# A relational graph pass that sums raw rows first and multiplies by the relation weights afterwards

### What does this kernel compute?

```python
hr = jnp.einsum('nd,rdo->rno', x, weight)          # 8 relations, 128x128 each
msg = hr[edge_type, src]
agg = jax.ops.segment_sum(msg, dst, num_segments=num_entities)
out = agg + x @ self_loop_weight + bias
return jax.nn.relu(out)
...
x = _layernorm(x + _L0_gnn_ref(...), axis=-1)
```

### Which lines change?

The table in HBM and its eight products per window are gone. GpSimd gathers fp32 rows of x itself, by source. TensorE sums a group's rows with an fp32 one-hot of 200 columns (8 relations x 25 destinations) in place of 25; ScalarE copies the 200 sums from PSUM; once per turn eight fp32 products with the relation weights, 100 columns each, turn the sums of four groups into 100 columns that VectorE adds to the accumulator. VectorE builds the 200-column one-hot by four instructions from an fp16 iota, and adds the pair counts of a group in one instruction in place of two. The index loads are reordered (sources first) and split at 96 partitions, the setup steps run in another order, and the count matrix is cleared at the start, half by GpSimd and half by VectorE.

```diff
-            for j in range(CH):
-                sp.sem_inc(s_slot[j], TURN)
-            with sp.Fori(0, NC) as c:
-                for j in range(CH):
-                    sp.wait_ge(s_relread, c * CH + (j + 3))
-                    for lo, hi in SPLIT:
-                        sp.dma_start(tables[0].ap().rearrange("(n r) f -> n (r f)", r=RELS)
-                                     [bass.ds(c * (CH * WIN) + (j * WIN + lo), hi - lo), :],
-                                     table0[lo:hi, j, :]).then_inc(s_slot[j], 16)
...
                             pool.indirect_dma_start(
-                                rows[:, b, k, 0:TABW[l]], None, tables[l].ap(),
+                                rows[:, b, k, 0:TABW[l]] if l > 0 else xrows[:, b, k, :], None,
+                                tables[l].ap() if l > 0 else x_in,
...
-            for j in range(CH):
-                pool.wait_ge(s_slot[j], TURN * (NC + 1))
+            pool.wait_ge(s_tr, 4)
             gathers(0)
...
+                def relation_sums(i, b):
+                    act.wait_ge(s_visit[0], i * SLOTS + (b + 1))
+                    act.wait_ge(s_wsum, i + 1)
+                    to_sbuf(relsums[:, :, b, :], p2[:, b % 2, 0:RD].rearrange("p (r d) -> p r d", r=RELS)
+                            ).then_inc(s_zread, 1)
+                def iteration(i, more):
+                    for b in range(SLOTS):
+                        if b < SLOTS - AHEAD or more:
+                            ahead = (i, b + AHEAD) if b < SLOTS - AHEAD else (i + 1, b + AHEAD - SLOTS)
+                            slot_indices(0, ahead[0] * SLOTS + ahead[1], ahead[1])
+                            slot_keys(*ahead)
+                        relation_sums(i, b)
...
-            for a, t in enumerate((dst, src, etype)):
+            for a, t in ((1, src), (0, dst), (2, etype)):
...
+                for lo, hi in ((0, 96), (96, HG - 1)):
+                    act.dma_start(stage[lo:hi, a, 1, :],
...
+                def sum_rows(to, b, par):
                     for k in range(T):
-                        what = hbuf[:, par, k, :] if l == 1 else rows[:, b, k, 0:F]
-                        last = pe.matmul(p2[0:wide, par, 0:VW], what, hot[:, par, k, :],
+                        last = pe.matmul(to, xrows[:, b, k, :], rdhot[:, par, k, :],
                                          start=(k == 0), stop=(k == T - 1))
+                def relation_products(to, sums):
+                    for r in range(RELS):
+                        last = pe.matmul(to, w0[:, r, :], sums(r), start=(r == 0), stop=(r == RELS - 1))
...
+                    pe.wait_ge(s_hot[0], i * (HOTS * SLOTS) + HOTS * (b + 1))
+                    pe.wait_ge(s_added[0], i * SLOTS + (b + 1))
+                    count_pairs(par)
+                    if before_rows is not None:
+                        products(before_rows)
+                    pe.wait_ge(s_rows[0][b], i * (16 * T) + 16 * T)
+                    pe.wait_ge(s_zread, i * SLOTS + (b + 1))
+                    sum_rows(p2[:, par, 0:RD], b, par).then_inc(s_visit[0], 1)
...
+                    for k in range(T):
+                        dve.tensor_scalar(rdhot[:, par, k, :], iota16[:, 0:RD], kinds[:, k:k + 1], None,
+                                          ALU.is_equal).then_inc(s_built, 1)
```

More of the change, by code:

```diff
@@ L38 @@
 AB = 1608
-HOTS = T + 2
-SETS = 3
-XHOTS = [T + 1, 1]
+HOTS = 2 * T + 1
+RD = RELS * VW
+XHOTS = [2 * T, 1]
+XSUMS = [2, 1]
 HG = NG // 2
@@ L166, in resgnn @@
         sbc = wide_rows[:, :, HID:HID + GE // (SLOTS * T)]
+        temp = [carve(turns, P, at + n * NG * T * 4, NG * T, F32).rearrange("p (g k) -> p g k", k=T) for n in range(2)]
+        rdhot = carve(accb, P, 0, 2 * T * RD, F32).rearrange("p (a k n) -> p a k n", a=2, k=T)
+        relsums = carve(turns, P, at, SLOTS * RD, F32).rearrange("p (r b d) -> p r b d", r=RELS, b=SLOTS)
+        xsums = carve(turns, P, at + SLOTS * RD * 4, RD, F32)
         at += SLOTS * T * (F + HEADS) * 4
@@ L214, in win @@
             return t[:, j // 4, P * (j % 4):P * (j % 4) + P]
-        s_padded = sem("index_pads_set")
-        s_idx_in = sem("indices_in")
+        dense_bank = [p2[0:WIN, j % 2, :] for j in range(CH)]
+        pair_bank = [flat(t)[0:SB, 512 - (KEYS - SB):512 + SB] for t in (p0, p1)]
+        tables = [None,
+                  nc.dram_tensor("table_msg", [N, HID], F32),
+                  nc.dram_tensor("table_att", [N, F + HEADS], F32),
+                  nc.dram_tensor("table_sum", [N, F], F32)]
+        s_padded = sem("index_pads_set")
+        s_idx_in = sems("indices_in", range(3))
+        s_sources = sem("sources_in_place")
+        s_zread = sem("relation_sums_read")
+        s_wsum = sem("relation_products")
+        s_wadded = sem("relation_products_added")
+        s_xz = sem("extra_relation_sums_read")
+        s_xw = sem("extra_relation_products")
         s_w_in = sem("weights_in")
@@ L418, in _ @@
             pool.memset(middle[:, :], -float(MID)).then_inc(s_const, 1)
-            pool.wait_ge(s_ranges, 2)
-            pool.memset(counts[:, LATE:NI * AB].bitcast(I32), 0).then_inc(s_zeroed, 1)
+            half = (NI * AB) // 8 * 4
+            pool.memset(counts[:, 0:half].bitcast(I32), 0).then_inc(s_zeroed, 1)
             def gathers(l):
@@ L572, in iteration @@
                     sum_counts(i)
[L574 to L583, removed]
+                act.wait_ge(s_passed, 1)
+                act.sem_inc(s_total)
+                source_row(0)
+                for b in range(AHEAD):
+                    slot(0, b)
+                with act.Fori(0, NI - 1) as i:
+                    iteration(i, True)
+                iteration(NI - 1, False)
             def slow_pass(l):
@@ L759, in edge_products, with relation_pass @@
                           w1b[:, :, :].rearrange("p k h -> p (k h)"), start=True, stop=True).then_inc(s_q, 1)
-            def edge_pass(l):
-                extra = pe.alloc_register(f"pe_extra_onehots_{l}")
+            def relation_pass():
+                extra, beyond = [pe.alloc_register(f"pe_extra_{e}_0") for e in ("onehots", "visits")]
                 pe.reg_mov(extra, 0)
-                hots, sets = ((HOTS, SETS), (1, 1))[l]
+                pe.reg_mov(beyond, 0)
                 def count_pairs(par):
+                    bank = pair_bank[par]
@@ new lines, in products, with group @@
+                def products(i):
+                    pe.wait_ge(s_zread, i * SLOTS + (SLOTS + 2))
+                    pe.wait_ge(s_wadded, i * SLOTS + SLOTS)
+                    relation_products(p3[:, 0, 0:SLOTS * VW],
+                                      lambda r: relsums[:, r, :, :].rearrange("p b d -> p (b d)")).then_inc(s_wsum, 1)
+                def group(i, b, before_rows=None):
+                    g, par = i * SLOTS + b, b % 2
+                    visits = load_packed(pe, g) // PACK
+                    pe.wait_ge(s_hot[0], i * (HOTS * SLOTS) + HOTS * (b + 1))
[6 more added lines that the diff above has]
+                    sum_rows(p2[:, par, 0:RD], b, par).then_inc(s_visit[0], 1)
+                    with pe.If(visits > 1):
+                        with pe.Fori(1, visits):
+                            pe.reg_add(extra, extra, XHOTS[0])
+                            pe.reg_add(beyond, beyond, 1)
+                            pe.wait_ge(s_xhot[0], pe.snap(extra))
+                            count_pairs(par)
+                            sum_rows(p3[:, 1, 0:RD], b, par).then_inc(s_xvisit[0], 1)
+                            pe.wait_ge(s_xz, pe.snap(beyond))
+                            relation_products(p3[:, 1, RD:RD + VW], lambda r: xsums[:, r * VW:(r + 1) * VW]
+                                              ).then_inc(s_xw, 1)
@@ new lines, in relation_pass, with message_pass, add_rows @@
+                group(0, 0)
+                with pe.Fori(0, NI - 1) as i:
+                    for b in range(1, SLOTS):
+                        group(i, b)
+                    group(i + 1, 0, i)
+                for b in range(1, SLOTS):
+                    group(NI - 1, b)
+                products(NI - 1)
+            def message_pass():
+                extra = pe.alloc_register("pe_extra_onehots_1")
+                pe.reg_mov(extra, 0)
+                def add_rows(par):
+                    for k in range(T):
+                        last = pe.matmul(p2[0:HID + 1, par, 0:VW], hbuf[:, par, k, :], hot[:, par, k, :],
@@ new lines, in message_pass @@
+                transpose_edges(0, 0)
+                edge_products(0, 0)
+                pe.wait_ge(s_ysplit, NC + 1)
+                pe.wait_ge(s_prod_read[1], NC + 1)
+                pick_rows(0, 0)
+                pick_rows(0, 1)
+                with pe.Fori(0, NI - 1) as i:
+                    for b in range(SLOTS):
+                        following = (i, b + 1) if b < SLOTS - 1 else (i + 1, 0)
+                        transpose_edges(*following)
```

(231 more changed lines are left out.)

355 lines of the change are left out of this document (142 added, 213 removed).

### What does the profiler show before the change?

How to read it: one execution, slowest core, us unless ns; L and a number is a source line. 1 busy time by engine, 2 the same in 40 slices (tenths; PEclk the granted TensorE clock), 3 DMA queues, 4 the chain that set the end, 5 groups by cost and what they waited for, 6 DMA issues and landing times.

```text
span 2358.3 us, 44192 instructions
## 1 busy us (share of the span) xinstructions
PE 1876.9 (80%) x10883; PEld 1448.7 (61%) x10884; DVE 1514.8 (64%) x4347; ACT 485.6 (21%) x1306; POOL 1457.4 (62%) x1493
## 2 busy tenths in 40 slices
PE   3887888888888887886798888888888886288696
PEld 2465566665655555665676767767777675267575
DVE  2466666666666656666677777777777776836456
ACT  2400000000000000001222222222222222354353
POOL 0377777777777777774677777777777772211010
PEclk9855555555555555555799999999999996589798
DMA  5511111111111111111233332323333330000000
GB/s 130 170 54 51 52 53 53 52 52 52 52 52 52 52 50 52 51 52 37 49 64 65 62 65 61 65 61 66 62 64 65 62 61 16 21 8 11 11 12 17
DMA packets 196332, 125.99 MB, mean 53 GB/s; under 512 B 130098, under 2 KB 169857, under 8 KB 196303
## 3 DMA queue, kind: packets, MB, share of 16 engines
q0 software_dynamic: 45472, 77.56, 13.6%
q1 hardware_dynamic: 150195, 46.89, 8.7%
q10 hardware_dynamic: 636, 1.20, 0.2%
HBM read 106.89 MB, written 18.65 MB: 53 GB/s over the span
## 4 chain that ended last, share of the span: by engine, by line
POOL 35%; issue 28%; DVE 14%; PE 13%; DMA 5%; ACT 2%; DVEq 2%; ACTq 1%; POOLq 0%; PEldq 0%; SPq 0%
POOL turns L429 34%; PE p L871 6%; DMA turns<-table_msg,idx 3%; PE p L811 2%; DVE late L1329 2%; PE p L881 1%; DVE shared L1318 1%; PE p L777 1%; DMA turns<-table_rel,idx 1%; DMA counts<-in_edge_type 1%; ACT turns L511 1%; DVE turns L1335 1%; ACTq L603 1%; DVE shared L1464 1%; DVE shared L1230 1%
## 5 line engine op out<-in xcount | busy, mean ns | idle before, releaser
L429 POOL DMA_INDIRECT turns<-table_rel,idx x784 | 747.2, 953 | 242.2 <-issue 241.0
L429 POOL DMA_INDIRECT turns<-table_msg,idx x637 | 618.2, 970 | 195.7 <-issue 187.5
L777 PEld LDWEIGHTS p<-turns 128*128 128x128 f32 x1568 | 349.1, 328 | 289.3 <-DMA turns<-table_rel,idx 289.3
L777 PE MATMUL p<-turns 128*128 128x25 f32 x1568 | 372.9, 391 | 192.2 <-DMA turns<-table_rel,idx 192.1
L811 PE MATMUL p<-acc,late 125*128 125x240 bf16 x3675 | 445.9, 280 | 19.4 <-DVE turns L1338 19.2
L768 PE MATMUL p<-late 128*125 128x500 bf16 x784 | 437.0, 634 | 5.5 <-DVE turns L1304 4.9
L811 PEld LDWEIGHTS p<-acc,late 125*128 125x128 bf16 x3675 | 375.7, 104 | 64.1 <-issue 30.0
L1297 DVE TENSOR_SCALAR late<-iota,turns 128x626 bf16<-128x626 f16 x784 | 267.0, 403 | 130.8 <-ACT turns L511 128.1
L1329 DVE TENSOR_SCALAR late<-srow,nodes 125x384 bf16<-125x384 f16 x1225 | 317.5, 328 | 46.5 <-issue 40.5
L768 PEld LDWEIGHTS p<-late 128*125 128x125 bf16 x784 | 175.8, 224 | 117.4 <-issue 116.5
L770 PE MATMUL p<-late 128*125 128x125 bf16 x784 | 243.2, 310 | 0.0
(11 more groups left out here) (187 smaller groups left out, 1927.5 us busy)
## 6 DMA issues: line engine op xcount, KB each, us to landing
turns<-table_rel,idx POOLq DMA_INDIRECT x784, 2.5
keys<-in_edge_attr SPq DMA_DIRECT2D x195, 64.0 KB
table_rel<-counts SPq DMA_DIRECT2D x25, 448.0 KB
turns<-in_src SPq DMA_DIRECT2D x49, 224.0 KB
turns<-table_msg,idx POOLq DMA_INDIRECT x637, 2.4
table_att<-shared SPq DMA_DIRECT2D x5, 288.8 KB
x<-in_x SPq DMA_DIRECT2D x1, 1400.0 KB
table_sum<-shared SPq DMA_DIRECT2D x5, 280.0 KB
```

What stands on the lines that cost most here:

```text
L429: pool.indirect_dma_start(rows[:, b, k, 0:TABW[l]], None, tables[l].ap(), bass.IndirectOffsetOnAxis(ap=idx[:, b, k:k + 1], axis=0),).then_ ...
L777: last = pe.matmul(p2[0:wide, par, 0:VW], what, hot[:, par, k, :], start=(k == 0), stop=(k == T - 1))
```

### How long did it take before?

| what | value |
|---|---|
| median of the runs | 2359.74 us |
| the profiled execution | 2360.16 us |
| its span | 2358.3 us |
| TensorE busy | 1876.9 us (80%) |
| VectorE busy | 1514.8 us (64%) |
| GpSimd busy | 1457.4 us (62%) |
| chain that ended last, GpSimd's gathers | 34.4% of the span |
| chain that ended last, "issue" | 28.2% of the span |

### What did the forecast say?

GpSimd's gathers were taken to bound the pass, 5.0 us per group, some 985 us over 196 groups, unchanged. An earlier front (40 to 55 us less) against a longer end (3 to 5 us more) gave 2314 us, range 2290 to 2362.

### Faster or slower?

The edit cost 3.0% of the run time.

The changed kernel takes 2428.71 us (median of 4 runs, 2427.64 to 2431.05) against 2359.39 us before in the same series: a ratio of 1.0298, 95% interval 1.0285 to 1.0311, so 69 us more. The forecast was 2314 us.

The account below looks back on a forecast made before the run.

Parts of the forecast that it names:

- The front: Before the gather stream: no wait for table stores, so gathers start at about 45 to 60 us, not 101; 40 to 55 us less.
- The gathers stay the limit: In the pass: all 784 GpSimd gathers and their 512-byte rows stay, so the floor of 5.0 us per group stays.
- VectorE gains 0.8 us per group: In the pass: VectorE, 3.1 us per group before, gains about 0.8 us and stays under the gathers' 5.0.
- TensorE: 5.7 us per group at 1.2 GHz: In the pass: TensorE takes 5.7 us per group at 1.2 GHz, 2.9 at 2.4; the clock was expected to rise partly.
- The end of the pass grows by 3 to 5 us: At the pass's end: a copy, eight products and four adds lengthen it by 3 to 5 us.
- The strongest way to the slower side: In the pass: clock stays 1.2 GHz, TensorE paces at 5.7 us per group, 135 us more against 48 saved; slower 0.14.

### Why was the prediction wrong?

The main cause of the 69 us is the order of VectorE's work. VectorE brings the relation products into the accumulator by four late adds in a row at the end of each turn of four groups: 4.5 us, of which 0.7 is work, ahead of the next one-hot build. TensorE then runs dry for 6.1 us, comes back at 1.2 GHz, and VectorE, one build ahead, waits for it in turn. With the same adds spread over the four groups of the next turn the kernel took 2320.2 us in place of 2428.7.

- *The front: 40 to 55 us saved, gathers from 45 to 60 us on.* The step was right and its size short: the first gather moved from 102.4 us (the prediction put it at 101) to 41.9 us, 60.5 us. The reordered index loads were all issued by 6.7 us, before by 32.9.
- *The gathers stay the limit at 5.0 us per group.* This failed. The pass paid 22.76 us per turn of four groups, not 20.1, and GpSimd waited for its indices; the pass grew by 130.0 us. With the late adds spread the gathers were the limit again, at 20.5 us a turn, and the kernel took 6 us more than the forecast of 2314.
- *VectorE gains 0.8 us per group and stays under 5.0.* This is the step that failed first. As busy time it was right: 3.9 us per group after, 3.1 before. But busy time was compared with the gathers' pace as if VectorE could work at any moment. Its stream is in order, builds one group ahead and has a wait for TensorE in each group, at which it stood in two of four; 2.7 us per turn of waits among the late adds, 1.5 us ahead of builds and 3.0 us for TensorE came on top of 15.5 us busy, and that is 22.7. The Trainium skill, "TensorE: Matmul & The Clock Gate", section "Architectural detail: the array is 16× 32×32, not 1× 128×128", states that the queues of ScalarE and VectorE are strictly first in, first out; the trace agrees, as the next build began at 601.33 us, only after the fourth add at 600.08 us.
- *TensorE: 5.7 us per group at 1.2 GHz, 2.9 us at 2.4 GHz.* The sum held: it was busy 3.7 us per group at a granted clock of 0.82, under the gathers' 5.0. What it left out is again the order: the relation products stand ahead of the row sums for which VectorE waits. With seven of eight products left out the kernel took 2361.1 us.
- *The end of the pass grows by 3 to 5 us: a copy, eight products, four adds.* It grew by 8.1 us, from 6.8 to 14.9 us behind the last gather. The larger cost of the adds lay in the 48 turns ahead of it, of which the prediction priced only the busy time. With three of the four late adds left out the kernel took 2312.1 us, with three of four 200-column one-hots left out 2325.7 us. These savings, and that of the products, overlap, as the gathers stop the first two at 20.5 and 20.7 us a turn, so they don't add up to shares.
- *The strongest way to the slower side: a clock at 1.2 GHz through the pass, 2447 us.* The side came true by another mechanism, and that 2428.7 lies near is chance. The granted clock was 0.82, up from 0.50, and TensorE was busy 65% of the time. In the turn that was looked at, the granted clock was 1.00 ahead of the pause of 6.1 us and 0.50 behind it, so this fall came with the pause; in every third turn the clock was low during the relation products too (0.52). The Trainium skill, "TensorE: Matmul & The Clock Gate", section "HAM oscillation — how this bites in real kernels", describes such a loop, in which a wait for data (there a DMA's) brings the throttle back and the next burst starts slow; the trace agrees with 0.52 us per pair count after the pause and 0.27 ahead of it. What the lower clock costs by itself was not measured. By estimate it is up to 1.8 of the 3.0 us per turn that VectorE waits for TensorE: in the turns whose products ran at 2.4 GHz VectorE waited 1.13 us for that group, and its other waits stood behind the slowed groups.

That the order of the late adds is enough to make the loss is shown by the kernel that keeps all work; putting the products behind the row sums, which leaves the burst, took 2401.0 us. It is not the only part of the loop: fewer products on TensorE or fewer one-hots on VectorE gave time back with the burst in place. Whether the pauses among the adds or the pause and slower clock of TensorE weigh more stays open, as one edit took them away together.

### What carries over to other kernels?

When two engines feed each other with one buffer's lead, add up each engine's stream over a whole turn, with its register loads, its waits on its own last result and its waits for the partner; a busy share under 70% on every engine, as here, can still be a full loop. Work that comes once per turn belongs into slots where its engine waits anyway, one piece at a time, and behind the instruction that feeds the partner. A bound that held before a change (here the gathers) holds after it only if no such loop is longer.

### What did the runs show of the hardware that was not expected?

A tiny add of 25 columns takes 0.18 us, but four of them in the changed kernel, with a register load each and a wait for the one ahead, came 0.84 to 0.90 us apart (597.45, 598.29, 599.19, 600.08 us); placed one by one behind a build, none of 117 showed idle time ahead of it. Whether the load or the wait takes the pause, no run tells.

TensorE's granted clock did not follow its busy share: 0.50 at 81% busy before, 0.82 at 65% after, and 0.88 at 72% with the late adds spread. No run was made to tell why.

The gathers of x took 973 to 997 ns on average over the pass in the kernels that ran (982 in the changed one) against 953 ns from the table, so the floor of a turn rose from 20.1 to about 20.5 us. The median gather stayed alike (944 to 947 ns, before 944), so it is a part of the gathers that takes longer. The kernel with one 200-column one-hot per group, whose VectorE is busy least, still had 989 ns, so the number of these one-hots does not explain it. In the changed kernel's stretch from 400 to 1000 us 27 of 421 gathers took over 1.2 us (12 of 476 before), and each of the 27 began 0.34 to 0.36 us ahead of a 200-column build. No run was made to show why; the cause stays open.
